# A gather moved ahead of two scatters, and a scaling behind a GELU, where a mixture-of-experts kernel passes from routing to its expert loop

### What does this kernel compute?

```python
def reference(x, cond, W_base, b_base, As, Bs, w1, b1, w2, b2, centroids, w_route):
    # x: (8, 512, 512), that is 4096 tokens of 512; 8 adapters of rank 16; 8 experts, 256 hidden each
    h  = einsum('btc,erc->bter', x, As)
    xc = einsum('btc,oc->bto', x, W_base) + b_base + 2.0 * einsum('bter,eor,be->bto', h, Bs, cond)
    logits = cosine(xc, centroids) + einsum('bsd,ed->bse', xc, w_route)
    gates  = softmax over the two largest logits of each token, 0 elsewhere
    hid = gelu(einsum('bsd,edh->bseh', xc, w1) + b1)
    return x + einsum('bse,bsed->bsd', gates, einsum('bseh,ehd->bsed', hid, w2) + b2)
```

### What was edited?

On GpSimd the two gathers of group 3, with the waits for the stored rows and gates, move ahead of the two scatters of group 0 and their wait for the filled output, and the two gathers of group 4 move ahead of the scatters of group 1. The order of groups was gather 2, scatter 0, gather 3, scatter 1, gather 4, gather 5, scatter 2; it becomes gather 2, gather 3, scatter 0, gather 4, scatter 1, gather 5, scatter 2. On ScalarE the scaling of group 1 moves from ahead of the GELU of group 2 to behind it and behind the conversions of group 2's hidden part and group 3's rows; the scaling of group 2 follows it directly.

```diff
             for a in range(2):
                 gather(2, a)
-            pool.wait_ge(out_init, 16 * (NT - 2))
-            for a in range(2):
-                scatter(0, a)
-
             for i in range(2):
                 pool.wait_ge(xc_stored[i], 16 * (NT // 2))
             pool.wait_ge(gates_stored, 16 * (B + 1))
             for a in range(2):
                 gather(3, a)
+            pool.wait_ge(out_init, 16 * (NT - 2))
+            for a in range(2):
+                scatter(0, a)
+            for a in range(2):
+                gather(4, a)
             for a in range(2):
                 scatter(1, a)
-            for a in range(2):
-                gather(4, a)
-
             for a in range(2):
                 gather(5, a)
             for a in range(2):
...
             for t in range(TB):
                 col_times_token(B - 1, t, slice(1, E))
-            for a in range(2):
-                scale(1, a)
-
             for f in range(FC):
                 gelu(2, f, 0)
             for a in range(2):
                 hidden_high(2, a)
             for a in range(2):
                 gathered_high(3, a)
+            for a in range(2):
+                scale(1, a)
```

### What does the profiler show before the change?

One profiled execution on the slowest core, in us unless ns is written; L12 is line 12 of the kernel. 1 busy time (PEld: TensorE's weight loads), 2 busy tenths in 40 slices (PEclk: granted clock), 3 DMA queues, 4 the chain that ended last, 5 costly groups with the idle time before them and its releaser, 6 DMA issues. The chain is left out here.

```text
span 462.6 us, 10584 instructions
## 1 busy us (share of the span) xinstructions
PE 412.6 (89%) x3088; PEld 379.3 (82%) x3088; DVE 299.0 (65%) x798; ACT 245.5 (53%) x592; POOL 219.6 (47%) x179
## 2 busy tenths in 40 slices
PE   2999999999999998889799999889879999989970
PEld 2999999999999988778688888778778788878850
DVE  2444879798797998956456656756646655655630
ACT  2345645565464547835365656556465656556540
POOL 0012201201012334756667767677677776677662
PEclk9999999999999999999799999999999999999996
DMA  6557696766867755668968878787788787888793
GB/s 223 207 185 228 210 270 204 213 218 199 260 205 227 216 174 139 106 174 171 208 119 153 142 148 137 150 134 146 117 157 145 136 153 138 160 125 157 130 140 48
DMA packets 37539, 78.32 MB, mean 169 GB/s; under 512 B 10224, under 2 KB 10608, under 8 KB 36864
## 3 DMA queue, kind: packets, MB, share of 16 engines
q0 software_dynamic: 16352, 39.11, 46.8%
q1 hardware_dynamic: 21152, 38.79, 27.2%
HBM read 50.37 MB, written 35.78 MB: 186 GB/s over the span
## 5 line engine op out<-in xcount | busy, mean ns | idle before, releaser
L428 POOL DMA_INDIRECT out<-y_out,scatter_ix x70 | 114.6, 1637 | 58.6 <-ACT y_out L633 27.1
L420 POOL DMA_INDIRECT rows<-xc_rows,gather_ix x74 | 75.5, 1020 | 36.2 <-issue 20.4
L1176 PE MATMUL ps_hid<-g_hi,w_hi 128*128 128x256 f32 x288 | 81.3, 282 | 1.7 <-DVE g_lo L1030 1.7
L1178 PE MATMUL ps_hid<-g_hi,w_lo 128*128 128x256 f32 x288 | 81.5, 283 | 0.0
L1177 PE MATMUL ps_hid<-g_lo,w_hi 128*128 128x256 f32 x288 | 81.4, 283 | 0.0
L1176 PE MATMUL ps_y<-w_hi,h_hi 128*128 128x512 f32 x144 | 60.6, 421 | 3.0 <-DVE h_lo L1037 2.2
L1292 PE MATMUL ps_rows<-ident,rows 128*128 128x128 f32 x288 | 43.4, 287 | 21.7 <-DMA rows<-xc_rows,gather_ix 20.0
L1045 DVE TENSOR_TENSOR y_raw<-ps_y,b_sb 128x512 f32<-128x512 f32 x72 | 49.6, 689 | 12.3 <-PE ps_y L1178 12.3
L1176 PEld LDWEIGHTS ps_hid<-g_hi,w_hi 128*128 128x128 f32 x288 | 54.4, 189 | 3.8 <-issue 1.9
L1178 PE MATMUL ps_y<-w_hi,h_lo 128*128 128x512 f32 x144 | 57.4, 399 | 0.0
L1177 PE MATMUL ps_y<-w_lo,h_hi 128*128 128x512 f32 x144 | 57.3, 398 | 0.0
(11 more groups left out here) (153 smaller groups left out, 821.4 us busy)
## 6 DMA issues: line engine op xcount, KB each, us to landing
x_in<-in_xT SPq DMA_DIRECT2D x32, 256.0 KB, 4.3
w_raw<-in_weights SPq DMA_DIRECT2D x16, 512.0 KB, 4.6
xc_rows<-xc SPq DMA_DIRECT2D x32, 256.0 KB, 2.3
out<-in_x SPq DMA_DIRECT2D x30, 256.0 KB, 4.4
b_sb<-in_b SPq DMA_DIRECT2D x8, 256.0 KB, 4.5
rows<-xc_rows,gather_ix POOLq DMA_INDIRECT x74, 4.4
out<-y_out,scatter_ix POOLq DMA_INDIRECT x70
base_nat<-in_base_w SPq DMA_DIRECT2D x1, 1024.0 KB, 5.1
```

Of the source, the lines that this page charges most:

```text
L420: pool.indirect_dma_start(rows[a][:], None, xc_rows[0:EARLY_BATCHES * TB * P, :] if early else xc_rows, bass.IndirectOffsetOnAxis(ap=gathe ...
L428: pool.indirect_dma_start(out, bass.IndirectOffsetOnAxis(ap=ix[a][:, 0:1], axis=0), y[a][:], None, compute_op=ALU.add).then_inc(landed[a], 16)
L1176: pe.matmul(dst, sta[0], mov[0], start=start, stop=False)
L1178: return pe.matmul(dst, sta[1], mov[0], start=False, stop=stop)
```

### How fast was the old version?

| | |
|---|---|
| median of 3 runs | 466.8 us (464.87 to 468.52) |
| profiled execution: own time, span | 464.41 us, 462.6 us |
| TensorE matmul busy | 412.6 us, 89% of the span |
| VectorE, ScalarE, GpSimd busy | 299.0, 245.5, 219.6 us (65%, 53%, 47%) |
| indirect scatters, GpSimd | 70, 1637 ns each |
| indirect gathers, GpSimd | 74, 1020 ns each, median 4.4 us from issue to landing |

### What was expected?

It took TensorE, busy 89% of the span, to bound the kernel. Its terms, -1.3 + 3 - 1 to 3, were put at about +0.7 us, giving 467.5 us, range 462 to 471.5.

### What happened to the run time?

The kernel now needs 1.1% more time.

| | before | after |
|---|---|---|
| median of the timed runs | 467.06 us (4 runs) | 471.31 us (4 runs) |
| lowest to highest | 464.87 to 468.52 us | 470.96 to 473.74 us |
| profiled execution: own time, span | 464.41, 462.6 us | 470.96, 469.2 us |
| TensorE matmul busy | 412.6 us | 414.7 us |

The four runs before are the three above and one more. The medians lie 4.2 us apart, and the ratio of after to before is 1.0112, with a 95% interval of 1.0063 to 1.0161: slower by about 1%. The busy times of the engines differ by 2.1 us at most, so most of the time went into waits.

The account below looks back on a forecast made before the run.

Parts of the forecast that it names:

- 1.3 us won: TensorE before the transposes of group 3: gathers 1 to 2 us earlier close the 1.31 us gap.
- 3 lost: TensorE at group 4's up products: scaling of group 2 waits for scatters 1, slips 3 to 5 us; TensorE loses about 3.
- 1 to 3 of the loss swallowed later: TensorE before the transposes of group 7: the 3.03 us wait for their gather absorbs 1 to 3 us of the loss.
- the lag: Scatter issue to landing as seen by scale 1: 5.3 us (187.95 to 193.21), applied to scatters 0 and 1.
- the strongest way to slower: Blocked scale 2 empties TensorE for 5 us, clock falls, scatter 3 slips: 472 us; slower by over 1% given 0.22.
- their issue would move by at most 1 us: GpSimd's scatter 2, issued at 206.07, hangs on gather 5 and scale 2; claimed to move at most 1 us.

### Why was the prediction wrong?

The change made the kernel about 1% slower (467.06 to 471.31 us, ratio 1.0112 with an interval of 1.0063 to 1.0161). The cause is ScalarE's program order. The scatters of group 1 now go out about 5 us later. The scaling of group 2 writes into the buffers that these scatters read, so it must wait until they have landed, and it stood ahead of the GELU of group 3 and the conversion of group 4's rows. ScalarE waited 6.47 us there, and TensorE idled 7.33 us before the up products (the first layer's) of group 4, where it had idled 1.65 us; the down products are those of the second layer. With the scaling of group 2 moved behind that GELU and those conversions, and the rest of the change kept, the gap was 1.65 us again and the kernel took 467.19 us, ratio 1.0008 (0.9970 to 1.0046); the same move in the kernel before gave 467.5 us, ratio 0.9995 (0.9949 to 1.0042), so the move itself wins nothing.

The prediction was 467.5 us, about no change; the measured time lies at the upper edge of its range, 462 to 471.5 us. It had the mechanism and mis-sized it. Its sum was 1.3 us won, 3 lost and 1 to 3 of the loss swallowed later; that is +0.7 to -1.3, and it took the +0.7. In the table below, the same terms are 0.1 us won at group 4, 7.1 lost by group 5 and 2.0 swallowed by group 9, together +5.0. So the swallowing was of its size, and what failed is the loss, put at 3 us, with the gain that was to go against it. The times are of TensorE, counted from the start of the transposes of group 2, which came 0.9 us earlier in the profiled execution after than in that of before:

| start of | before | after | with scale 2 moved |
|---|---|---|---|
| transposes, group 3 | 8.9 | 7.5 | 7.5 |
| transposes, group 4 | 16.7 | 16.6 | 16.6 |
| up products, group 4 | 19.4 | 25.0 | 19.3 |
| transposes, group 5 | 22.9 | 29.9 | 23.3 |
| transposes, group 7 | 39.8 | 44.5 | 39.8 |
| transposes, group 8 | 49.3 | 52.2 | 48.2 |
| transposes, group 9 | 56.2 | 61.2 | 56.3 |
| transposes, group 13 | 84.5 | 89.5 | 84.0 |

1. It said that the gathers of group 3 would come 1 to 2 us earlier and close a gap of 1.31 us on TensorE. They did: 8.1 us behind the gathers of group 2 instead of 9.6, and the transposes of group 3 started 1.4 us earlier. But 1.3 us were not won: TensorE went on to the routing lists, whose one-hot rows VectorE had not finished, and waited 1.18 us there. At the transposes of group 4 the gain is 0.1 us.

2. It said that the scaling of group 2 would wait for the scatters of group 1, landing at 203 to 206, that the GELU of group 3 and TensorE's up products of group 4 would slip 3 to 5 us with it, and that TensorE would lose about 3 us. The mechanism is what happened; the size was short. The landings were seen at 205.1 and 206.4, the GELU of group 3 slipped from 201.67 to 207.09 (6.3 us in the count of the table), and the up products of group 4 came 5.6 us later. The GELU stands behind both halves of the scaling: with the second landing at 206, as predicted, and 0.7 us for the second half, it could begin at 206.7, 5 us late, so the prediction's own times gave the upper end and its sum took the lower. Beside that, the lag was taken from one scatter (5.3 us), and these two took 7.0 and 6.3 us. In both profiles GpSimd shows a scatter as busy for about 1.6 us; the landing is read from the wait on ScalarE. The Trainium skill, in "Perfetto Trace Analysis", section "DMA Instruction — SWDGE (GPSIMD)", says that the profiled end of such an instruction is the end of descriptor generation and not of the data's movement; by that rule the 1.58 us row at 200.04 says nothing on landing, and the trace agrees, with 6.3 us to the landing.

3. The stall brought a clock loss that the sum left out and only the sentence on the strongest way to slower named. From 210 to 215 us the granted clock was 0.58 behind 7.33 us without a matmul, and the up products of group 4 took 4.9 us (209.85 to 214.73); in the kernel before, at full clock, it was 3.1 us from their start at 205.17 to 208.28, where the 0.40 us wait for group 5's gather begins. That is the step from 5.6 to 7.0 us in the table, less that 0.40 us wait. The Trainium skill's page "TensorE: Matmul & The Clock Gate", section "Part 1: The HAM clock gate", has the array throttled by default and released by activity; the trace agrees, with 0.58 behind the idle stretch and 1.00 in the next 5 us.

4. It said that a later wait of 3.03 us, for the gather of group 7, would swallow most of the loss. That gather stands behind the scatters of group 3, these behind the scaling of group 3, which waited for the scatters of group 2; and their issue would move by at most 1 us. It did move little (206.07 to 206.74), but the scaling of group 3 no longer waited for them. It waited for VectorE's `y_raw`, which is group 3's down products with the bias added, and TensorE works those behind the late up products of group 4. So the scaling of group 3 began at 218.07 instead of 213.79, the scatters of group 3 went out at 219.70 instead of 215.42 and the gather of group 7 at 223.51 instead of 219.24: 4.3 us each. The gather of group 6, which stands ahead of those scatters and waits for the transposes of group 5, was late too (216.26 instead of 210.26), but GpSimd was done with group 6's gathers and idle for 1.14 us when the scatters went. TensorE's wait did shrink, from 3.03 to 0.39 us, and the half clock that the kernel before shows at 225 to 230 us (0.50), behind that wait, is missing after the change: of 7.0 us at group 5, 4.7 are left at group 7 and 2.8 at group 8. But the gathers stay late. TensorE waits 0.76 us for that of group 8 and 2.14 us for that of group 9, which goes out at 241.09 instead of 236.78, and is 5.0 us behind again at groups 9 and 13. So part of what the wait swallowed was lost again.

5. The way to slower was named rightly: the blocked scaling of group 2 empties TensorE, the clock falls there, the scatters of group 3 slip, 472 us. That is what happened; it was given as the exception, because the sum took the low end of the slip, left the clock out, and did not follow what else moves the later wait.

The two halves of the change don't each carry a share. With the scaling of group 1 moved alone the kernel took 470.54 us (ratio 1.0076, 1.0037 to 1.0116): the gathers of group 4 stand behind scatters that now wait 5.90 us for that scaling, and TensorE idles 4.00 us for them, while the scaling of group 2 waits 5.10 and 1.97 us for the same scatters. With the gathers moved alone it took 472.21 us (ratio 1.0121, 1.0035 to 1.0207): the scaling of group 1, still ahead of the GELU of group 2, waits 4.44 us for the scatters of group 0, and TensorE idles 4.35 us.

### What carries over to other kernels?

Where a transfer is moved back, look up who waits for its landing, on which engine, and what stands behind that wait in the engine's program: here the wait was harmless behind the next group's GELU and conversions and cost 4 us in front of them. Before a later wait is counted as slack that swallows a delay, follow its releaser back: if the delayed work stands anywhere in that chain, as group 3's down products did, the wait moves along. The releaser can change, too: here the scaling of group 3 passed from waiting for a scatter to waiting for VectorE. And a gap closed on the busiest engine is a gain only up to the next input that isn't ready: 1.4 us shrank to 0.1 us within one group.

### What did the runs show of the hardware?

The scatters that add to the output take long to land, and not always as long: they occupy GpSimd for 1.6 us, and ScalarE saw those of group 1 landed 7.0 and 6.3 us after their issue in the changed kernel, with the DMA engines busy 0.87 to 0.95 of the time between 200 and 210 us; the median over that whole kernel is 5.0 us. Whether the busy DMA engines made the difference is not shown.

The half clock behind an idle stretch came where the stretch was: 0.58 from 210 to 215 us behind 7.33 us without a matmul in the changed kernel, 0.50 from 225 to 230 us behind 3.03 us in the kernel before.
